# Linear attention: features ahead of differences, map ahead of output, early keys in its last tiles and between down products, root ahead of copies

### Which function is being tuned?

```
x = x + L0_xattn(layernorm(x), context)        # cross attention with a mask
x = x + L0_attn(layernorm(x))                  # linear attention, causal in each batch's 64 rows
x = x + L0_ffn(layernorm(x))                   # feed forward, int8 fake quantisation
x = x + L1_xattn(layernorm(x), context)        # its keys need the context alone
x = x + L1_attn(layernorm(x)); x = x + L1_ffn(layernorm(x))

# linear attention: features of q and k, 16 heads of 16
p = z @ W_map.T + b;  feature = concat(softmax(p), softmax(-p))
numer = q . cumsum(k v);  denom = max(q . cumsum(k), 1e-6);  y = numer / denom;  y @ w_out.T

# feed forward: one scale for all of x, one for all of the hidden values
xq = round(x / s) * s;  h = silu(xq @ gate.T) * (xq @ up.T);  hq = round(h / s2) * s2;  hq @ down.T
```

### What does the change do?

In linear attention POOL's list has the features of tile t ahead of the distances of tile t+1, with one more wait (`ftq_ready`) for the buffer that they overwrite. PE's list has the map of tile t+2 ahead of the output of t-2; the output goes to bank BFK, so it waits until ACT has emptied that bank, the key transposes wait until the output before has been added, and the heads no longer wait for that. On DVE the features of t+2 stand ahead of the addition to `lat`. Four early-key pieces are put into iterations 8 and 9, two in each, ahead of the output product, in banks 2 and 3. In the feed forward the root and the sigmoid stand ahead of all takes, 9 pieces are left of the 13 during the norm, and the last four stand one each behind the down products of tiles 2, 3, 4 and 5. There are 48 pieces as before; SP's list has four stores and a context load more in linear attention and as many fewer behind, so the loads for the second layer stand behind four more stores.

Before, the `qf_hi` pairs of all eight tiles stood in a row, and the four takes behind the last one. The core of the diff:

```diff
+TAIL_PIECES = 4
+TAIL_BANKS = (2, 3)
-            early.store(sp, LA_PIECES)
+            early.store(sp, LA_PIECES + TAIL_PIECES)
 # POOL, linear attention
-            distances(0)
-            for t in range(TILES):
+            def features(t):
                 c = t % 2
-                if t + 1 < TILES:
-                    distances(t + 1)
                 pool.wait_ge(inv_ready, t + 1)
                 if t >= 2:
                     pool.wait_ge(ftk_ready, t - 1)
+                    pool.wait_ge(ftq_ready, t - 1)
...
+            distances(0)
+            distances(1)
+            features(0)
+            for t in range(1, TILES):
+                features(t)
+                if t + 1 < TILES:
+                    distances(t + 1)
 # PE, linear attention
-                    mm = pe.matmul(bank[:, BO, D:2 * D], catT[:, t % 2, k, :], w_out[:, k, :],
+                    mm = pe.matmul(bank[:, BFK, 0:D], catT[:, t % 2, k, :], w_out[:, k, :],
...
+                    if t >= 3:
+                        pe.wait_ge(y_taken, t - 2)
...
-                if t >= 2:
-                    output(t - 2)
                 if t < TILES - 2:
                     feature_map(t + 2)
+                if t == TILES:
+                    pe.wait_ge(weight_ready, 2 * TILES)
+                if t >= TILES:
+                    early.project(pe, TAIL_PIECES // 2, TAIL_BANKS)
+                if t >= 2:
+                    if t < TILES:
+                        pe.wait_ge(kfT_ready, t + 1)
+                    else:
+                        pe.wait_ge(y_taken, t - 2)
+                    output(t - 2)
                 if 1 <= t <= TILES:
                     pe.wait_ge(weight_ready, 2 * t)
-                    if t >= 2:
-                        pe.wait_ge(y_taken, t - 1)
 # ACT, linear attention
+                if t >= TILES:
+                    early.take(act, TAIL_PIECES // 2, TAIL_BANKS)
                 if 1 <= t <= TILES:
                     ho.take_on_scalar(act, t - 1, BO)
 # DVE, linear attention
+                if t < TILES - 2:
+                    features(t + 2)
                 if t >= 2:
...
-                if t < TILES - 2:
-                    features(t + 2)
 # feed forward
-FILL_NORM, FILL_SCALE, FILL_TRANSPOSE, FILL_MAX, FILL_INT, FILL_END = 13, 3, 2, 4, 4, 4
-FILL_FIRST = 4
+FILL_NORM, FILL_SCALE, FILL_TRANSPOSE, FILL_MAX, FILL_INT = 9, 3, 2, 4, 4
+FILL_DOWN = (2, 3, 4, 5)
...
-            early.take(act, FILL_FIRST)
             ln.on_scalar(act)
...
-            early.take(act, FILL_NORM - FILL_FIRST)
+            early.take(act, FILL_NORM)
 # both on PE (project) and on ACT (take), in the loop over the down products' tiles
-            early.take(act, FILL_END)
+                if t in FILL_DOWN:
+                    early.take(act, 1)
```

More of the change, by code:

```diff
@@ L1583, in _ @@
                     sums(t + 1)
+                if t < TILES - 2:
+                    features(t + 2)
                 if t >= 2:
                     dve.wait_ge(y_ready, t - 1)
-                    dve.tensor_tensor(core.lat[:, t - 2, :], bank[:, BO, D:2 * D], core.lat[:, t - 2, :],
+                    dve.tensor_tensor(core.lat[:, t - 2, :], bank[:, BFK, 0:D], core.lat[:, t - 2, :],
                                       ALU.add).then_inc(y_taken, 1)
-                if t < TILES - 2:
-                    features(t + 2)
                 for half in range(2):
@@ L1831, in _ @@
                 mm.then_inc(y_ready, 1)
-            early.project(pe, FILL_END)
+                if t in FILL_DOWN:
+                    early.project(pe, 1)
 class TileNorm:
```

### What does the profiler show before the change?

The page is one execution under the profiler, slowest core; times in us unless marked ns, Lnnn a source line. Parts: engine busy times, 40 slices in busy tenths (PEclk is TensorE's granted clock), DMA queues, the critical chain, the costliest instruction groups (busy, mean ns, idle before and its releaser), DMA issues. The chain is left out here.

```text
span 1333.5 us, 31723 instructions
## 1 busy us (share of the span) xinstructions
PE 1218.8 (91%) x12656; PEld 890.7 (67%) x12658; DVE 947.6 (71%) x1529; ACT 857.2 (64%) x1373; POOL 672.6 (50%) x911
## 2 busy tenths in 40 slices
PE   6999999999999979897978999998889998988886
PEld 3677777677777765555646777676667676866654
DVE  3888787877778855674766877675856677757674
ACT  3777767777777744543655776777667676676331
POOL 1776575566566532330014455464645566755633
PEclk9999999999999979998989999999999999999898
DMA  4323212111323003002641021002011222000000
GB/s 162 102 61 101 85 57 78 57 57 57 94 75 128 1 10 111 1 1 67 208 127 43 33 65 59 29 33 65 33 53 36 65 65 65 34 2 1 5 9 20
DMA packets 32850, 78.44 MB, mean 59 GB/s; under 512 B 4416, under 2 KB 16448, under 8 KB 28480
## 3 DMA queue, kind: packets, MB, share of 16 engines
q1 hardware_dynamic: 32704, 76.42, 18.9%
HBM read 69.07 MB, written 7.34 MB: 57 GB/s over the span
## 5 line engine op out<-in xcount | busy, mean ns | idle before, releaser
L701 POOL TENSOR_TENSOR ca_fold<-ca_probT 128x512 f32<-128x512 f32 x128 | 164.0, 1281 | 213.4 <-ACT ca_probT L924 213.3
L933 ACT ACTIVATE ca_probT<-bank 128x512 f32<-128x512 f32 x256 | 139.8, 593 | 99.1 <-PE bank L830 97.7
L830 PE MATMUL bank<-ident,ca_prob 128*128 128x128 f32 x1024 | 144.6, 282 | 7.7 <-DVE ca_picked L1025 5.3
L799 PE MATMUL bank<-ca_kT,ca_q_blk 32*128 32x512 f32 x512 | 146.0, 646 | 4.9 <-ACT ca_prob L916 2.6
L807 PE MATMUL bank<-ca_q_blk,ca_kT 32*128 32x128 f32 x2048 | 150.1, 285 | 0.0
L924 ACT ACTIVATE ca_probT<-ca_probT 128x1024 f32<-128x1024 f32 x128 | 135.4, 1058 | 14.8 <-DVE ca_probT L1013 9.3
L743 PE MATMUL bank<-ca_ctxT,ca_wk 128*128 128x512 f32 x256 | 129.0, 603 | 9.0 <-DMA ca_bk<-in_L_xattn_bk 9.0
L759 PE MATMUL bank<-wv,ctxT 128*128 128x256 f32 x512 | 129.6, 382 | 0.9 <-ACT ca_probT L933 0.2
L830 PEld LDWEIGHTS bank<-ident,ca_prob 128*128 128x128 f32 x1024 | 110.0, 141 | 27.5 <-DVE ca_picked L1025 7.7
L845 PE MATMUL bank<-ca_probT,ca_v 128*32 128x128 f32 x4096 | 126.8, 276 | 1.3 <-ACT ca_v L906 1.3
L807 PEld LDWEIGHTS bank<-ca_q_blk,ca_kT 32*128 32x128 f32 x2048 | 125.6, 188 | 2.4 <-DVE ca_probT L1013 2.4
(11 more groups left out here) (324 smaller groups left out, 2555.6 us busy)
## 6 DMA issues: line engine op xcount, KB each, us to landing
ca_ctxT<-in_ctxT SPq DMA_DIRECT2D x16, 1024.0 KB, 5.4
ctxT<-in_ctxT SPq DMA_DIRECT2D x16, 1024.0 KB, 4.8
ca_mask_i<-in_mask SPq DMA_DIRECT2D x32, 256.0 KB, 6.3
ek_ctxT<-in_ctxT SPq DMA_DIRECT2D x12, 512.0 KB, 6.0
early_k<-ek_out SPq DMA_DIRECT2D x48, 128.0 KB, 3.4
ca_kT<-early_k SPq DMA_DIRECT2D x12, 512.0 KB, 5.9
ca_mask_col_i<-in_mask_keys SPq DMA_DIRECT2D x16, 256.0 KB, 6.5
lat<-in_x SPq DMA_DIRECT2D x1, 1024.0 KB, 4.8
```

What stands on the lines that cost most here:

```text
L701: pool.tensor_tensor(f[:, :, :], p[:, 0:4, :], p[:, 4:8, :], ALU.add).then_inc(self.fold_step, 1)
L799: mm = pe.matmul(self.core.bank[:, 2 + half, :], self.q_blk[rows, b % 2, u, :, :], self.kT[rows, b % 2, u, :], start=True, stop=True, tile ...
L830: tr = pe.transpose(self.core.bank[:, x, n * P:(n + 1) * P], self.prob[:, s % 2, (4 * h + n) * P:(4 * h + n + 1) * P], self.core.ident[:, :])
L933: self.banks.free(act.activation(self.probT[:, n % 2, 4 * h:4 * h + 4, 2 * (s % 2) + 1, :], self.core.bank[:, x, :].rearrange("p (n q) -> ...
```

### What were the times without the change?

| | us |
|---|---|
| timed runs | 1333.16, 1339.17, 1341.50 (median 1339.17) |
| profiled execution | 1335.32 |
| its span | 1333.5 |
| PE busy in the span | 1218.8 (91%) |
| DVE, ACT, POOL busy | 947.6, 857.2, 672.6 |
| linear attention | from 505.0 to about 617.5 |
| feed forward of layer 0 | from 617.5 to about 689.0 |

### What happened to the run time?

The edit hardly moved the run time (-0.18%).

| | before | after |
|---|---|---|
| median of 20 runs each, us | 1336.55 (1331.16 to 1341.50) | 1333.12 (1329.95 to 1335.83) |
| ratio | 1 | 0.9982, 95% interval 0.9973 to 0.9990 |
| profiled execution, us | 1335.32 | 1334.66 |
| its span, us | 1333.5 | 1332.9 |

The quotient of the two medians is 0.9974; it lies in the same interval. The profiled execution of before lies 1.2 us under its median, that of after 1.5 above its own: the two traces differ by 0.7 us where the medians differ by 3.4. To see where time went I cut the span where PE starts a part: the first transposes of linear attention (511.47 before, 511.17 after), the feed forward's norm, the first product of the down scale (`qf_down_wide`), the second layer's first keys (L743).

The account below looks back on a forecast made before the run. No engine was full; the linear attention loop went round a chain of waits. Terms -3.2 (linear attention), -2.5 (norm) and +1.3 (down products, first keys) gave -4.4 from 1337.3, so 1332.9, forecast 1333 us, range 1328 to 1341.

Parts of the forecast that it names:

- Loop: Linear attention loop: reordering removes PE's waits for features, ACT's copy and the addition; -6.3 us, between 5.7 and 7.5 gained.
- Tail pieces: Last two linear attention iterations: four early-key pieces on PE's path, partly covering waits; +3.1 us, between 2.2 and 4.0.
- Norm: Feed forward's norm: root 4.95 us earlier, less 2.45 for PE's low clock; -2.5 us, between -4.95 and +1.35.
- the rival without low clock: Feed forward's norm: PE's pause leaves the clock alone, so the whole 4.95 us is gained, 1330.5; chance 0.10.
- Down products: Down products, tiles 2 to 5: takes form a serial chain of 3.2 us a tile; gains only 0.2 us.
- First keys: Second layer's first keys: PE has paused, so its matmuls start at low clock; +1.5 us, between 0 and 3.4.
- The sum: Whole kernel: -3.2 linear attention, -2.5 norm, +1.3 down products with first keys, together -4.4 us.
- the low level among the down products: Rival: PE's low clock adds 1.6 us a chain in three of four chains, 4.8 us, giving 1338; chance 0.27.
- the case of slower: Rival: low clock through both new pauses, norm +1.35 and four down-product chains 6.4 us, giving 1343; chance 0.07.
- The blocking of DVE and POOL: Rival, linear attention loop: DVE's difference waits some 0.7 us for POOL in four iterations, 2.8 us, 1336; chance 0.08.

Follow-up runs that it names:

- e1: The kernel before with only the reordered linear attention loop, no tail pieces, feed forward as before: 1328.41 us, ratio to before 0.9935 to 0.9969.
- e5: The changed kernel with ACT taking two early-key pieces ahead of the root and seven behind it: 1327.10 us, ratio to before 0.9923 to 0.9949.
- e4: The changed kernel with ACT's take of each down-product piece behind the next tile's rounding: 1326.80 us, ratio to before 0.9920 to 0.9952.
- e9: The changed kernel with POOL's distances of a tile held until DVE's own distances of that tile are done: 1334.06 us (one run).

### Why was the prediction right, and where it was not?

The time, 1333 against 1333.12, was right. Its parts were right in direction but for the down products, and not all in size; the parts of the profiled pair add to -0.6 us where -4.4 was forecast, so that the time came out so close is luck.

- **Loop, -6.3, at most -7.5**: the mechanism held. e1 measured -7.16 with the wait for the last mask in it, 0.4 us, so the loop alone gave about -7.6, the upper bound. PE's idle time went, and with it ends of matmuls that now overlap (8.41 us busy became 7.93). The upper bound was taken from DVE's busy 7.97, but that fell to 7.65 and PE is what bounds the iteration.
- **Tail pieces, +3.1, at most 4.0**: mis-sized: 4.36 by e1 and 0.4 for the mask, 4.8. At 2.4 GHz the second pair would have taken 1.99 instead of 3.29 and the output 1.03 instead of 1.36: 1.63 less, which leaves the forecast's 3.1. The step that failed is that I priced the clock in the norm and among the down products, but not here.
- **Norm, -2.5**: -2.10. The root did come 0.04 us behind the variance (DVE's variance ends at 617.93, the root starts at 617.97). I took 2.45 for the low clock; 9.19 - 6.34 = 2.85 it was. By the Trainium skill (TensorE: Matmul & The Clock Gate, What's actually happening) the slow clock is the state that activity has to release; the 0.50 of the 619.20 window agrees. e5 shows the rival without low clock: there the part did give more.
- **Down products, -0.2**: +0.31, within the bounds; the chain came out at 3.38 us a tile, not 3.2, as the step from product to piece took 0.86 (673.31 to 674.17), not 0.7. That a moved take makes a ring of ACT and PE was seen; that the ring could be opened by one tile's delay (e4, -4.1) was not.
- **First keys, +1.5, at most 3.4**: the step that failed most. At the first folds +1.14 was lost, close to the forecast, but the rest of the second layer lost 3.1 more through further low stretches, which I had ruled out by writing that the second layer matters only through its start.
- **The sum**: -4.4 forecast, -3.4 by the medians, -0.7 between the profiled pair. The number came out because I started from the mean of four executions (1337.3, against a median of 1336.55 over twenty) and because the changed kernel's median lies 0.9 to 1.5 us under the three executions of this schedule or nearly it that were profiled (1334.66, 1334.09, e9's 1334.06). In which part its shorter executions differ, no trace here shows.
- **The rivals**: the low level among the down products did not come: the clock was 1.00 from 666 to 682 us. Of the case of slower one half came: the norm's pieces began at the low level, 1.7 us apart, but went on at the high one; the down products' did not. The blocking of DVE and POOL is real (e9) but did not lengthen the loop: in the change DVE's difference starts 0.12 us before the features' shown end and still takes 0.69. In e9 POOL is the later one. The other order stands in the second layer of the change: a 128x1 product on DVE that starts 0.42 us behind a POOL product lasts to that one's end (1272.77 and 1272.76), and takes 0.16 us later, when POOL stands still.

```profile
1271.37 1.39 POOL L2300 TENSOR_TENSOR ca_fw_raw<-ca_fw_raw,wi_gateT 128x704 f32<-128x704 f32 x1
...
1271.79 0.98 DVE L1905 TENSOR_TENSOR ca_fn_rstd<-ca_fn_rstd,ca_fn_fix 128x1 f32<-128x1 f32 x1
...
1294.10 0.16 DVE L1905 TENSOR_TENSOR ca_fn_rstd<-ca_fn_rstd,ca_fn_fix 128x1 f32<-128x1 f32 x1
```

The rule quoted from the Trainium skill (SBUF — State Buffer, Who interferes with whom), that the one that starts first keeps the ports for its whole length, agrees with the 0.98 us here; in e9's case the later one lost 0.48 of 0.61. So a wait like the rival's does occur in this program; in the loop's rows DVE's difference comes only as the features end.

### What carries over to other kernels?

Work that fills one in-order engine's wait, but must be taken by another in-order engine ahead of that engine's next step, turns two engines that overlapped into a ring; let it be taken one round later (1.83 us a piece became 0.27). Put such filler singly into waits of its own size, not in pairs ahead of a product (4.36 us, of which 1.63 was low clock, became nothing). Price the lower clock at every place where the change makes PE pause, and count what runs at PE's pace for a long way behind it, not the next few matmuls.

### What did the runs show of the hardware?

GpSimd's difference of two SBUF operands takes 1.54 us beside VectorE's difference of the same size and 1.06 apart from it, where VectorE worked beside it on instructions with one of two operands in PE's banks, while VectorE's difference takes 0.69 in both. The other way round, a tiny VectorE product (128x1) took 0.98 us instead of 0.16 when it started inside a GpSimd product, and ended with it. One low stretch of TensorE's clock in the second layer, 3.2 us and more at 0.50 in the windows above, cost the change 1.67 us for good, though the engine has idle time in that part (2.35 of 3.20 us busy in the window of before): nothing behind it made the loss up in 490 us.
